# A new order of steps in the drain of a fused mixer and feed-forward kernel, with the transposes of g in two steps

**Profiler page.** The page is one execution under the profiler, slowest core; times in us unless marked ns, Lnnn a source line. Parts: engine busy times, 40 slices in busy tenths (PEclk is TensorE's granted clock), DMA queues, the critical chain, the costliest instruction groups (busy, mean ns, idle before and its releaser), DMA issues.

```text
span 1432.9 us, 25628 instructions
## 1 busy us (share of the span) xinstructions
PE 1408.6 (98%) x9433; PEld 1133.9 (79%) x9433; DVE 1141.1 (80%) x2521; ACT 642.7 (45%) x1300; POOL 284.4 (20%) x335
## 2 busy tenths in 40 slices
PE   7999999999999999999999999899999999999998
PEld 3678787887887887887887887679888888888887
DVE  5799999999999999999999999756646445464542
ACT  5656566566575566576575565322202112120110
POOL 1012222222213213213212212221010211102101
PEclk9999999999999999999999999999999999999999
DMA  9413213213213213123222223612120202202010
GB/s 339 142 52 120 97 39 133 97 38 138 100 46 133 79 56 121 60 95 112 73 91 97 68 104 124 231 45 71 56 88 0 89 22 67 72 18 89 8 52 30
DMA packets 56411, 125.00 MB, mean 87 GB/s; under 512 B 6439, under 2 KB 10067, under 8 KB 52189
## 3 DMA queue, kind: packets, MB, share of 16 engines
q1 hardware_dynamic: 55744, 123.27, 24.2%
q10 hardware_dynamic: 540, 0.07, 0.0%
HBM read 97.62 MB, written 25.69 MB: 86 GB/s over the span
## 4 chain that ended last, share of the span: by engine, by line
PE 87%; issue 5%; DVE 3%; ACT 2%; POOL 1%; DMA 1%; POOLq 0%; SPq 0%; DVEq 0%; ACTq 0%
PE bank L1461 26%; PE bank L2049 18%; PE bank L2079 9%; PE bank L1615 7%; PE bank L1613 6%; PE bank L56 5%; PE bank L1550 4%; PE bank L1578 3%; PE bank L1527 2%; PE bank L1593 2%; PE bank L333 2%; PE bank L1451 1%; PE bank L2030 1%; DVE decay L1069 1%; DVE xBC L994 1%
## 5 line engine op out<-in xcount | busy, mean ns | idle before, releaser
L994 DVE SCALAR_TENSOR_TENSOR xBC<-conv_in,wconv,xBC 128x256 f32<-128x256 f32 x480 | 240.6, 526 | 5.2 <-ACT xBC L709 4.4
L1884 ACT ACTIVATE silu_gate<-bank,params 128x512 f32<-128x512 f32 (+1 forms) x99 | 63.5, 642 | 366.1 <-PE bank L2049 345.2
L1956 DVE SCALAR_TENSOR_TENSOR hidden<-bank,params,silu_gate 128x512 f32<-128x512 f32 (+1 forms) x99 | 68.3, 690 | 125.6 <-PE bank L2049 124.4
L618 POOL TENSOR_TENSOR X_D<-X,Drow 128x1024 f32<-128x1024 f32 x32 | 64.8, 2025 | 390.6 <-ACT X_D L793 318.1
L2079 PE MATMUL bank<-W_down,hidden_high 128*128 128x512 f32 x374 | 138.9, 390 | 0.0
L2049 PE MATMUL bank<-ff_h_high,W_gate 128*128 128x512 f32 (+1 forms) x352 | 132.1, 379 | 0.0
L2049 PE MATMUL bank<-ff_h_high,W_up 128*128 128x512 f32 (+1 forms) x352 | 130.9, 376 | 0.3 <-DVE hidden L1956 0.3
L2049 PE MATMUL bank<-ff_h_low,W_gate 128*128 128x512 f32 (+1 forms) x352 | 130.9, 376 | 0.0
L2049 PE MATMUL bank<-ff_h_low,W_up 128*128 128x512 f32 (+1 forms) x352 | 130.9, 376 | 0.0
L2079 PE MATMUL bank<-W_down,hidden_low 128*128 128x512 f32 x330 | 128.4, 389 | 0.0
L1461 PE MATMUL bank<-h_high,W_in_high 128*128 128x256 f32 x640 | 126.5, 320 | 0.7 <-ACT z_dt L732 0.6
(11 more groups left out here) (194 smaller groups left out, 3230.0 us busy)
## 6 DMA issues: line engine op xcount, KB each, us to landing
decay<-sums_scratch SPq DMA_DIRECT2D x32, 1024.0 KB, 4.8
wq_rows<-wqT SPq DMA_DIRECT2D x33, 256.0 KB, 4.2
widened_scratch<-wq_rows SPq DMA_DIRECT2D x33, 256.0 KB, 2.0
x_tile<-x SPq DMA_DIRECT2D x32, 256.0 KB, 3.0
x_resid<-x SPq DMA_DIRECT2D x32, 256.0 KB, 2.8
x_scratch<-x_resid SPq DMA_DIRECT2D x32, 256.0 KB, 2.3
ff_x_resid<-x_scratch SPq DMA_DIRECT2D x32, 256.0 KB, 4.5
out<-ff_x_resid SPq DMA_DIRECT2D x32, 256.0 KB, 2.0
```

What stands on the lines that cost most here:

```text
L618: nc.gpsimd.tensor_tensor(A.XD[:].rearrange("p (h d) -> p h d", h=H), A.X[:].rearrange("p (h d) -> p h d", h=H), A.Drow[:].unsqueeze(2).br ...
L994: nc.vector.scalar_tensor_tensor(A.xc[b][:, m, :], A.raw[:, m, j:j + SC], A.wconv[:, m, j:j + 1], A.xc[b][:, m, :], ALU.mult, ALU.add).the ...
L1956: nc.vector.scalar_tensor_tensor(hid, self.ups[m % 2][:, 0:size], self.T.sup[:, m:m + 1], B.sg[m % 2][:, 0:size], ALU.mult, ALU.mult).then ...
```

**Old kernel.**

| | before |
|---|---|
| time, median of 3 | 1435.24 us |
| the profiled execution | 1434.76 us, span 1432.9 us |
| TensorE (PE) busy | 1408.6 us, 98% |
| VectorE (DVE) busy | 1141.1 us, 80% |
| ScalarE (ACT) busy | 642.7 us, 45% |
| granted TensorE clock | 0.998 |
| drain, 897 to 960 us: PE / DVE / ACT busy | 56.21 / 42.82 / 17.41 us of 63 |

**Computes.**

```python
mod = (silu(c) @ wmod).reshape(2, 6, 1, -1)
sa, ca, ga, sb, cb, gb = (mod[:, i] for i in range(6))
ga, gb = (sign(g) * max(abs(g), 0.25) for g in (ga, gb))

def mixer(u):
    zxbcdt = u @ W_in.T
    z, xBC, dt_raw = split(zxbcdt, [1024, 1280, 16])
    dt = softplus(dt_raw + dt_bias)
    xBC = silu(causal_conv4(xBC) + b_conv)
    X, Bm, Cm = split(xBC, [1024, 128, 128])       # 16 heads of 64
    y = ssd(X, dt * A, Bm, Cm, 64) + Dp * X        # y_diag + y_off, states carried
    g = y * silu(z)
    g = g * rsqrt(mean(g * g) + 1e-5) * norm_w
    return g @ W_out.T

def ffn(x):                                        # hidden width 1408
    return qlinear(silu(qlinear(x, wq_gate, s_gate)) * qlinear(x, wq_up, s_up), wq_down, s_down)

x = x + ga * mixer(layernorm(x) * (1 + ca) + sa)
x = x + gb * ffn(layernorm(x) * (1 + cb) + sb)
```

**Modification.** The steps stay the same in kind and number. Three things differ. `transpose_g` takes the half f as an argument, and in the drain other steps stand between the two halves; in the turns they still follow each other. `project_out`, used in all turns and the drain, first waits for the high part of g alone and takes the products in the order high-high, low(W)-high(g), then waits for the low part of g, then for its second half in f32; each group runs over k, where before k was outermost. In the drain the lists of TensorE, VectorE and ScalarE have a new order: `scores_G` ahead of `y_off`, both `scores` of a chunk together, `states(0, 0)` one project earlier, `project(0, 5)` behind the transposes of g, `low_g(1)` ahead of two of the hidden tiles, and `project_out(1)` ahead of `project(0, 10)`.

```diff
--- before.py
+++ after.py
@@ -935,17 +935,17 @@
             ff.silu_gate(act, 0, 2)
             evac_B(n, u, 0)
             ff.silu_gate(act, 0, 3)
+            ff.silu_gate(act, 0, 4)
             evac_x(n, u, 1)
             evac_g(n, u, 0)
+            ff.silu_gate(act, 0, 5)
             square(u, 0)
-            ff.silu_gate(act, 0, 4)
-            ff.silu_gate(act, 0, 5)
             ff.silu_gate(act, 0, 6)
+            ff.silu_gate(act, 0, 7)
             scale_out(n, u, 0)
-            ff.silu_gate(act, 0, 7)
-            ff.silu_gate(act, 0, 8)
             evac_g(n, u, 1)
             square(u, 1)
+            ff.silu_gate(act, 0, 8)
             ff.silu_gate(act, 0, 9)
             ff.silu_gate(act, 0, 10)
             scale_out(n, u, 1)
@@ -1393,44 +1393,44 @@
             n, u, b = N, N - 1, 0
             mask_G(u)
             scores(u, 0, 0)
+            scores(u, 0, 1)
             ff.read_rows(dve)
-            ff.hidden(dve, 0, 0)
-            scores(u, 0, 1)
             read_yoff(n, u, b, 0, 0)
             decay_S(u, b, 0, 0)
-            read_yoff(n, u, b, 0, 1)
+            ff.hidden(dve, 0, 0)
             decay_S(u, b, 0, 1)
             read_ydiag(n, u, 0, 0)
+            read_yoff(n, u, b, 0, 1)
             ff.hidden(dve, 0, 1)
+            read_ydiag(n, u, 0, 1)
             decay_X(n, u, 0)
-            read_ydiag(n, u, 0, 1)
             gate(n, u, b, 0)
             ff.hidden(dve, 0, 2)
             read_state(u, b, 0, 0)
             scores(u, 1, 0)
+            scores(u, 1, 1)
+            read_state(u, b, 0, 1)
+            low_g(n, u, 0)
             ff.hidden(dve, 0, 3)
-            low_g(n, u, 0)
-            read_state(u, b, 0, 1)
-            read_yoff(n, u, b, 1, 0)
             decay_S(u, b, 1, 0)
             ff.hidden(dve, 0, 4)
-            scores(u, 1, 1)
+            read_yoff(n, u, b, 1, 0)
+            ff.stats(dve, 1, 0)
+            ff.hidden(dve, 0, 5)
+            decay_S(u, b, 1, 1)
             read_ydiag(n, u, 1, 0)
-            ff.hidden(dve, 0, 5)
             read_yoff(n, u, b, 1, 1)
-            decay_S(u, b, 1, 1)
             read_ydiag(n, u, 1, 1)
             gate(n, u, b, 1)
             ff.hidden(dve, 0, 6)
+            ff.stats(dve, 1, 1)
+            low_g(n, u, 1)
             ff.hidden(dve, 0, 7)
             ff.hidden(dve, 0, 8)
-            low_g(n, u, 1)
-            ff.stats(dve, 1, 0)
-            ff.stats(dve, 1, 1)
             ff.hidden(dve, 0, 9)
             ff.norm(dve, 1, 0)
+            ff.norm(dve, 1, 1)
             ff.hidden(dve, 0, 10)
-            ff.norm(dve, 1, 1)
 
             wait(dve, out_step, N, 2 * NC, 0)
 
@@ -1578,24 +1578,22 @@
             nc.tensor.matmul(state[:, 0:W], A.Btok[:], A.X[:, f * W:(f + 1) * W],
                              start=True, stop=True).then_inc(state_done, 1)
 
-        def transpose_g(n, u, c):
+        def transpose_g(n, u, c, f):
             wait(pe, gated, u, NC, c + 1)
-            for f in range(2):
-                if n != N:
-                    ps = t_wait(pe, t_emptied, n, ("g", c, f), -1)
-                elif f == 0:
-                    ps = t_wait(pe, t_emptied, n, ("g", c, 0), 0)
-                else:
-
-                    wait(pe, glo_done, u, NC, c + 1)
-                for q in range(4):
-                    k = 4 * f + q
-                    mm = nc.tensor.transpose(ps[:, q * P:(q + 1) * P], A.yt[:, k * P:(k + 1) * P], A.ident[:])
-                mm.then_inc(t_filled, 1)
+            if n != N:
+                ps = t_wait(pe, t_emptied, n, ("g", c, f), -1)
+            elif f == 0:
+                ps = t_wait(pe, t_emptied, n, ("g", c, 0), 0)
+            else:
+                ps = tps[0]
+                wait(pe, glo_done, u, NC, c + 1)
+            for q in range(4):
+                k = 4 * f + q
+                mm = nc.tensor.transpose(ps[:, q * P:(q + 1) * P], A.yt[:, k * P:(k + 1) * P], A.ident[:])
+            mm.then_inc(t_filled, 1)
 
         def project_out(n, u, c):
-            t_wait(pe, t_emptied, n, ("g", c, 1), 1)
-            wait(pe, glo_done, u, NC, c + 1)
+            wait(pe, ghi_done, u, NC, c + 1)
             if n == 1:
                 pe.wait_ge(setup.wout_scaled, KI - KH)
                 pe.wait_ge(setup.wout_low, KH)
@@ -1608,9 +1606,13 @@
             else:
                 ps = a_wait(pe, a_emptied, n, ("out", c), 0)
 
-            for k in range(KH):
-                for i, (wp, gp) in enumerate(PARTS):
-                    nc.tensor.matmul(ps[:], gT[gp][:, k, :], Wo[wp][:, k, :], start=(k == 0 and i == 0), stop=False)
+            for wp, gp in sorted(PARTS, key=lambda part: part[1]):
+                if gp == 1:
+                    wait(pe, glo_done, u, NC, c + 1)
+                for k in range(KH):
+                    nc.tensor.matmul(ps[:], gT[gp][:, k, :], Wo[wp][:, k, :],
+                                     start=(k == 0 and wp == gp == 0), stop=False)
+            t_wait(pe, t_emptied, n, ("g", c, 1), 1)
             for k in range(KI - KH):
                 mm = nc.tensor.matmul(ps[:], A.gT[:, k, :], A.Wo[:, k, :], start=False, stop=(k == KI - KH - 1))
             mm.then_inc(a_filled, 1)
@@ -1689,7 +1691,8 @@
             if own:
                 project_tile(n, 7)
             if bef:
-                transpose_g(n, u, 0)
+                transpose_g(n, u, 0, 0)
+                transpose_g(n, u, 0, 1)
             if own:
                 project_tile(n, 8)
             if bef:
@@ -1707,7 +1710,8 @@
                 project_z(n, 1)
             if bef:
                 states(n, u, 1, 0)
-                transpose_g(n, u, 1)
+                transpose_g(n, u, 1, 0)
+                transpose_g(n, u, 1, 1)
             if own:
                 turn_flag(n)
                 project_z(n, 2)
@@ -1722,8 +1726,8 @@
         def drain(project):
 
             n, u, b = N, N - 1, 0
+            scores_G(n, u, b)
             y_off(u, b, 0, 0)
-            scores_G(n, u, b)
 
             wait(pe, split, N, 2 * NC, 2 * NC)
             wait(pe, a_emptied, N, A_USES, -3)
@@ -1739,25 +1743,27 @@
             y_diag(n, u, 0, 1)
             transpose_B(n, u, b, 0)
             project(0, 2)
+            states(n, u, 0, 0)
             project(0, 3)
-            states(n, u, 0, 0)
             project(0, 4)
             states(n, u, 0, 1)
             transpose_x(n, u, b, 1)
+            y_diag(n, u, 1, 0)
+            transpose_g(n, u, 0, 0)
+            y_off(u, b, 1, 0)
+            transpose_g(n, u, 0, 1)
             project(0, 5)
-            y_diag(n, u, 1, 0)
-            transpose_g(n, u, 0)
-            y_off(u, b, 1, 0)
             project_out(n, u, 0)
             y_off(u, b, 1, 1)
             y_diag(n, u, 1, 1)
             project(0, 6)
             project(0, 7)
             project(0, 8)
-            transpose_g(n, u, 1)
+            transpose_g(n, u, 1, 0)
             project(0, 9)
+            transpose_g(n, u, 1, 1)
+            project_out(n, u, 1)
             project(0, 10)
-            project_out(n, u, 1)
 
         turns(lambda: setup.tensor(pe, lambda: transpose_ln(0, -1)), first, turn)
         ff.tensor(pe, drain, lambda: wait(pe, a_emptied, N, A_USES, 0))
```

**Predicted.** TensorE sets the pace, with short stops for VectorE and ScalarE. Gains of 1.6 + 0.9 less 0.5 make 2.0 us, moving the net's first transpose from 954.14 to near 952.1: 1433.2 us, 8 in 10 between 1431.2 and 1435.0.

**Effect.** About level: a run takes 0.19% less time than it did.

The changed kernel takes 1432.5 us, the median of 13 runs (1431.7 to 1433.97), against 1435.39 us for 13 runs of the kernel before; the medians are 2.9 us apart. The ratio is 0.9981, 95% interval [0.9974, 0.9989], which makes it 2.7 us less, between 1.6 and 3.7 us. The forecast was 1433.2 us, within 1431.2 to 1435.0.

What follows compares the result with a forecast made beforehand.

Steps and rivals of the forecast that it cites:

- the new wait of the states product: Drain: states product comes one hidden tile earlier, while the scaling of X stands behind more of VectorE's list; costs 0.5 us.
- That only the drain would move, and no work would go: Listed drain waits, about 6.5 us, are all a new order can win; no product is taken away.
- The waits for g's low part: Drain, second transposes of g, both chunks: 3.0 us of waits become 1.4 with steps put between, a gain of 1.6.
- the new wait for hidden tile 7: Drain, chunk 1: upward product of the tile put between needs hidden tile 7, which VectorE starts behind the low part; 0.8 us.
- The wait of y_off: Start of the drain: 0.9 us wait for VectorE's read of the bank goes, as no hidden tile precedes that read.
- that for X_D: Drain: TensorE's 0.6 us wait for X_D stays, as TensorE comes earlier by about as much as VectorE.
- The two waits of the transposes of x: Drain: transposes of x wait 1.6 us for the only bank, as before.
- the new order of W_out's products "in the fifteen turns moves no work": Turns: the new order of W_out's products moves no work and is counted as nothing.
- The way to the other side: Drain: waits for hidden tile 7 and the scaling of X are each 2 us; nothing is won, 1435.5 us.

**Why the prediction was right in its sum, and where a step missed.**

**The main cause.** The change removes idle time of TensorE in the drain: from the products that spread the gate rows to the first transposes of the feed-forward net it takes 51.15 us in place of 53.49, 2.34 us less, with as many matmuls and the same time from there to the end (478.8 and 478.9 us). That is nearly all of the 2.7 us (1.6 to 3.7) by which the time fell. Three things make it, each shown by undoing it alone in the changed kernel. VectorE's order at the head of the drain is worth 0.92 us. The steps put between the two transposes of g, which wait for VectorE to read one bank, are worth 1.42 us. Taking W_out's products with the high part of g first is worth 1.03 us, but only as a repair: without it the new list has a wait of its own. The three sum to 3.4 us and not to 2.34, since the last one only cancels a cost that the new list makes itself; the new wait of the states product (0.32 us) and 0.3 us won around g's transposes and W_out of chunk 0 about cancel each other.

**That only the drain would move, and no work would go: right.** With the new product order alone in the old kernel the time was 1434.44 us for 1434.8 (ratio 0.9997, 0.9988 to 1.0006) and the drain 53.50 us for 53.49. Nor did the turns: from W_out's first f32 product to its last they took 788.55 us before and 788.53 in the changed kernel.

**The waits for g's low part, from 3.0 us to about 1.4, a gain of 1.6: right in kind, a little low at chunk 0.** The wait at chunk 0 was put at 0.6 us and is 0.64. At chunk 1 a project step hides it wholly, and the new wait for hidden tile 7 was put at 0.8 us and is 0.86. By the starts of TensorE's instructions, the stretch from the second y_diag of chunk 0 to the last y_off became 0.73 us shorter although the new wait of the states product, 0.32 us, lies in it: that is 1.05 us where 0.8 was counted. The stretch from there to the net's first transposes, with W_out of chunk 1, became 0.69 us shorter where 0.8 was counted.

**The wait of y_off, 0.9 us, goes, while that for X_D stays: right.** The profile names no releaser for y_off's wait ("issue"), and the forecast read it as a wait for VectorE's read of the bank. It vanishes in the changed kernel, and the wait for X_D is 0.52 us for 0.56. With VectorE's old head of the list put back alone, y_off waited 0.86 us again, the part of the drain up to the second y_diag was 9.42 us as before (8.50 changed), and the time was 1433.55 us. The two waits of the transposes of x, 1.6 us together, stayed too, as forecast.

**A new wait of 0.5 us at the states product: right in kind, 0.3 us in size.** It is not in the list of TensorE's matmul waits. It shows as 0.32 us of idle in the row of the weight loads, released by VectorE's scaling of X, because the last products of the hidden tile before it are still recorded as busy:

```profile
912.30 0.30 PEld L1578 LDWEIGHTS bank<-X,B_rows 128*128 128x128 f32 x2 [0.32 <-DVE X L1104]
```

**That the new order of W_out's products "in the fifteen turns moves no work", and so counts as nothing: the step that missed.** It holds for the fifteen turns that the sentence spoke of, but the sum has no term for the drain. There W_out's products of chunk 1 now follow the second transposes of g at once, and ScalarE's copy of what they wrote takes 0.60 us. With the old product order put back into the changed kernel TensorE stood 0.74 us by the wait's row and lost 1.03 us; with the high part first it does not stand there. Because the forecast saw neither this wait nor its cure, its sum came out nearly right by luck, 2.0 us for 2.34. Had the lists alone been changed, 2.0 us would have been too much by 0.7: the drain without the new product order gained 1.31 us (53.49 less 52.18).

**The way to the other side, two new waits of 2 us each: did not come.** They are 0.86 and 0.32 us. (By the forecast's own terms two waits of 2 us would have lost 0.7 us, which is 1435.9 us and not the 1435.5 that it named.) The wait for hidden tile 7 was needless even so, since VectorE idled 1.59 us just ahead of the low part. With that tile put ahead of the low part the wait went, nothing took its place, and the time was 1431.36 us (ratio 0.9977 to the kernel before), the drain 1.11 us shorter still.

**The 0.3 us of chunk 0 that the rows of the waits leave out.** The starts place most of them. From the first transposes of g to the step behind both transposes and the y_off the list took 3.47 us before and 2.54 in the changed kernel, 0.93 less, where the rows of the wait give 0.8. The twelve products of W_out with the high and low parts took 3.01 us before and 2.78 in the changed kernel. Before, they stood straight behind the f32 products of y_off, and the first took 0.46 us to the next one, where the later ones took 0.23; now a project step stands between. The 2.78 us are there too with the transposes of g side by side (2.77) and with the old product order put back, so neither the split nor the product order makes the difference. Moving the project step alone was not tried.

**What to carry to other kernels.**

Where one bank serves two steps with an evacuation between, put between them a step that needs neither, and then look at what the moved step itself waits for on the engines that evacuate: here the step put in hid a wait of 1.6 us and met a new one of 0.9. An order of equal products was worth the wait that it could hide: nothing where the inputs were long there, 1.0 us where one of them was still being copied. When a term of VectorE's list moves behind a wait, look whether the engine idles in front of that wait; work that fits into the idle time goes ahead of it.

**What the runs showed of the hardware that was not expected.**

The waits of TensorE priced here cost more than their rows say. In the changed kernel's timeline of TensorE around the wait for hidden tile 7, the starts are 0.12 us apart in the stream while each matmul is recorded as 0.28 us long:

```profile
940.67 0.28 PE L2055 MATMUL bank<-h_high,W_gate 128*128 128x256 f32 x1
940.79 0.28 PE L2055 MATMUL bank<-h_low,W_gate 128*128 128x256 f32 x1
941.93 0.39 PE L2055 MATMUL bank<-h_high,W_up 128*128 128x256 f32 x1 [0.86 <-DVE hidden L1962]
942.15 0.28 PE L2055 MATMUL bank<-h_low,W_up 128*128 128x256 f32 x1
```

From 940.79 to 941.93 are 1.14 us, 1.02 more than the stream's step, and the first matmul behind the wait takes 0.22 us to the next one, 0.10 more. Together 1.12 us, and with hidden tile 7 put ahead of the low part, which takes the wait away, the drain is 1.11 us shorter. The row says 0.86, as the overlap of 0.16 us (0.28 less 0.12) is taken off and the slow restart is not counted. The Trainium skill, in "Perfetto Trace Analysis", section "Tensor Engine Instruction (MATMUL, LD_WEIGHTS)", states that TensorE's end times are estimated and not observed; this trace agrees, and shows that the price of a wait is read from the starts. By this working a wait under 0.16 us behind such products cannot be seen in the matmul row at all, and that of 0.32 us ahead of the states product was not listed there.

A second observation bears on every size taken from VectorE. In the changed kernel the cast of hidden tile 0 took 1.57 us; the same cast of the next tile took 0.29 us. First VectorE's timeline, then GpSimd's:

```profile
905.50 1.57 DVE L1965 CAST hidden_high<-hidden 128x256 fp32r<-128x256 f32 x1
...
909.76 0.29 DVE L1965 CAST hidden_high<-hidden 128x256 fp32r<-128x256 f32 x1
```

```profile
905.02 1.90 POOL L618 TENSOR_TENSOR X_D<-X,Drow 128x1024 f32<-128x1024 f32 x1 [6.34 <-ACT X L748]
```

The cast began while GpSimd's product (905.02 to 906.92 us) was under way and ended 0.15 us behind it. In the kernel before it was the decay of the state that met this product, and it took 1.79 us where its twin took 0.67; there GpSimd's product in turn, begun at 905.29 us while a VectorE product of two inputs in SBUF ran (904.60 to 905.82), took 2.29 us and not 1.90. The Trainium skill, in "SBUF — State Buffer", section "Summary: rules for kernel authors", states that where VectorE is in a 2-port mode, or has two SBUF inputs while GpSimd reads SBUF, the second of the two to issue is blocked until the first has finished. The durations and ends of these rows agree with that; they do not show the mode in which the cast ran.

The moved list did not get rid of these 1.1 to 1.3 us at chunk 0: it handed them from one instruction to another. In both kernels they lay ahead of the read that the second y_diag waits for, which may be why that wait stayed at 0.5 us; no run tries it. But the stall hangs on what meets GpSimd's product. At its next one, before, a cast was caught again:

```profile
929.47 0.88 DVE L1959 CAST hidden_high<-hidden 128x256 fp32r<-128x256 f32 x1
```

In the changed kernel that product (926.38 us, 1.90 long) ran beside VectorE's reads of PSUM and a statistics step, none of them slower than elsewhere, and the cast that began as it ended took 0.31 us. An order that puts such steps beside the first product as well was not tried.
